# The scan stage's order of work: the next block's u, B and convolution chain moved ahead of their steps

## Chip, cores and metric

The kernel runs on one core of a Trainium2 chip. Its time is the device time of one execution in microseconds, the median of several runs.

## What is computed

The input is x of 4 images, 128 channels, 64 by 64 pixels, in float32. A first layer (layer norm, attention over the 4096 pixels with four heads, projection, a two-layer network with gelu) is followed by a second, which the change is about:

```python
y = conv3x3(x) + conv_b                       # 128 channels
seq = y.reshape(B * H * W, 8, 16)             # each pixel row of 128 is 8 tokens of 16
xi, z = split(seq @ in_proj.T)                # 32 wide each
xc = silu(causal_conv4(xi) + conv1d_b)
dt, Bm, Cm = split(xc @ x_proj.T, [1, 17])    # 1, 16, 16 wide
dt = softplus(dt @ dt_proj.T + dt_proj_b)
dA  = exp(dt[..., None] * A)                  # 32 x 16 states
dBx = dt[..., None] * Bm[:, :, None, :] * xc[..., None]
for t in range(8):                            # the scan over 8 tokens
    h = dA[t] * h + dBx[t]
    ys[t] = sum_n(h * Cm[t])
ym = (ys + D * xc) * silu(z)
out = ym @ out_proj.T
return x + silu(group_norm(out))              # over the image
```

The reshape of y takes 128 neighbouring values of the image memory as one sequence. The kernel walks an image in eight blocks of 512 pixels of all 128 channels.

## The kernel before, in words

The program loops over the four images. For each it makes the first layer and then the scan stage: `mblocks` runs eight blocks S of 512 pixels, the first and the last written out, the six between in a loop of two bodies (`par` 0 and 1, so that buffers alternate). All five engines have an order written out by hand; they meet by semaphores only. An engine runs its list strictly in that order, so a wait holds up all that stands behind it.

In a block, the scan has steps t = 1 to 7 (t = 0 is only the inputs). A step is:

- TensorE `decay_rates(S, par, t)`, L679: eight recorded matmuls give dt times A in four PSUM banks. For t = 1 it waits until step 7's product of the block before has read those banks, for others until the sum of step t - 1 has.
- ScalarE `decays(S, t)`, L985: two exponentials in place.
- VectorE `decayed`, L1242: two products (a pair each 1024 wide) of decay and state; then `added`, L1251, two sums with the inputs; then `inputs(S, par, t + 1)`, L1227, two products of u and B that fill the next state slot. `gate`, L1267, follows after steps 1 and 5 for the block before. Step 7 has no sum: its input's part of y goes through `direct`.
- GpSimd `times_c`, L1387, two products of a state with C, once the next step has read the state, and `fold`, L1393, which halves it. After its products of step 4 it makes dt and u of the next block (`dt_u`, L1372, L1374).

Beside the steps of block S, TensorE and ScalarE prepare block S + 1 (the "front": `conv` L603, `turn` L614, `xi_half` L623, `z_pair` L633, `dt_half` L639, `c_columns` and `b_columns` L646, `turn_u` L667) and finish block S - 1 (`sum_4567`, `sum_23`, `sum_1` at L712, `direct` L692 and L696, `turn_y` L735, `out_project` L745). The front goes through two PSUM banks, 6 and 7, in the fixed order of `FRONT`, with a ScalarE read (`conv_rows` L942, `turned_rows` L945, `silus` L949 and L955 with two table loads, `dt_parts` L964 and L965, `soft_dt` L970 and L972, `c_rows` L976, `u_rows` L980, `gated_rows` L992, `out_rows` L995) between each product and the next one in that bank. B's columns have bank 5, y's sums bank 4.

Waits that matter here: `b_columns(S + 1)` waits for all inputs of S (`s_dbx`). `turn_u(S + 1, 0)` waits for GpSimd's u (`s_u`) and for ScalarE's read of C. `c_columns` waits for the read of the first dt bank. `direct(S, 0)` waits for VectorE's gate of S - 1's second half (`s_gate`). `inputs(S, 6)` and the gate wait for `sum_4567(S - 1)`. `inputs(S + 1, 0)` waits for B's columns and for the first half of u. `sum_4567(S, lo, hi)` takes columns lo to hi of eight.

Of the kernel before, what the change touches and what calls it, by code (L numbers as in the profile page):

```python
# [102 lines left out]
L, F, E, ST_N, DCONV = 8, 16, 32, 16, 4  # L103
# [6 lines left out]
FOLDED = ST_N // 2  # L110
# [11 lines left out]
def build(nc, x_in, consts_in, raw_in, out, B):  # L122
# [7 lines left out]
    with ExitStack() as ctx:  # L130
# [234 lines left out]
        def _(pe):  # L365
# [19 lines left out]
            with pe.Fori(0, B) as b:  # L385
# [210 lines left out]
                def conv(S, lo, hi):  # L596
                    M = M0 + S
                    if lo == 0:
                        pe.wait_ge(s_fr, M * len(FRONT) + 1)
                        pe.wait_ge(s_br, back_read(M - 3, "y1"))  # L600
                    for n in range(lo, hi):
                        rows = x2[:, ds(8 * S + n // 3, 8), n % 3:n % 3 + SIDE]
                        mm = nc.tensor.matmul(ps[:, BANK["conv"], :].rearrange("p (r w) -> p r w", r=8),  # L603
                                              w("conv")[:, 128 * n:128 * n + 128], rows,
                                              start=(n == 0), stop=(n == 8))
                    if hi == 9:
                        mm.then_inc(s_fw, 1)
# [62 lines left out]
                def decay_rates(S, par, t):  # L670

                    M = M0 + S
                    if t == 1:
                        pe.wait_ge(s_dt, START + M + 1)
                        pe.wait_ge(s_mul, START + M * 14)
                    else:
                        pe.wait_ge(s_add, M * 12 + 2 * (t - 1))
                    for r in range(RB):
                        mm = nc.tensor.matmul(ps[:, r, :], dtT[32 * r:32 * r + 32, par, 128 * t:128 * t + 128],  # L679
                                              negA[32 * r:32 * r + 32, :, :].rearrange("p n e -> p (n e)"),  # L680
                                              start=True, stop=True)
                        if r % 2 == 1:
                            mm.then_inc(s_da, 1)
# [34 lines left out]
                def sum_23(S, par, lo, hi):  # L718
                    sum_states(S, (2, 3), par, lo, hi)
# [4 lines left out]
                def sum_4567(S, par, lo, hi):  # L724
                    sum_states(S, (4, 5, 6, 7), par, lo, hi)
# [38 lines left out]
                def scan_block(S, par, first, last):  # L764
                    other = 1 - par
                    decay_rates(S, par, 2)
                    if not last:
                        conv(S + 1, 0, 6)
                    decay_rates(S, par, 3)
                    if not last:  # L770
                        conv(S + 1, 6, 9)
                    if not first:
                        direct(S - 1, other, 1)
                        sum_4567(S - 1, other, 0, 1)
                    if not last:
                        turn(S + 1)
                    decay_rates(S, par, 4)
                    if not first:
                        sum_4567(S - 1, other, 1, 2)
                    if not last:  # L780
                        for n in range(2):
                            xi_half(S + 1, n)
                        for n in range(2):
                            z_pair(S + 1, n)
                    if not first:
                        sum_4567(S - 1, other, 2, 3)
                    decay_rates(S, par, 5)
                    if not last:
                        for n in range(2):
                            dt_half(S + 1, other, n)  # L790
                    if not first:
                        sum_4567(S - 1, other, 3, FOLDED)
                    decay_rates(S, par, 6)
                    if not last:
                        c_columns(S + 1, other)
                    if not first:
                        turn_y(S - 1, 0, not last)
                    direct(S, par, 0)
                    sum_23(S, par, 0, 2)
                    decay_rates(S, par, 7)  # L800
                    if not last:
                        for n in range(2):
                            turn_u(S + 1, n)
                        b_columns(S + 1, other)
                        decay_rates(S + 1, other, 1)
                    sum_23(S, par, 2, 4)
                    if not first:
                        turn_y(S - 1, 1, not last)
                    sum_23(S, par, 4, FOLDED)
                    sum_1(S, par)  # L810
                    if not first:
                        out_project(S - 1, not last)
# [15 lines left out]
        def _(act):  # L828
# [20 lines left out]
            with act.Fori(0, B) as b:  # L849
# [157 lines left out]
                def scan_block(S, par, first, last):  # L1007
                    other = 1 - par
                    decays(S, 2)
                    decays(S, 3)  # L1010
                    if not last:
                        conv_rows(S + 1)
                        turned_rows(S + 1)
                    decays(S, 4)
                    if not last:
                        silus(S + 1, other)
                    decays(S, 5)
                    if not last:
                        dt_parts(S + 1)
                        soft_dt(S + 1)  # L1020
                    decays(S, 6)
                    if not last:
                        c_rows(S + 1, other)
                    if not first:
                        gated_rows(S - 1, 0)
                    decays(S, 7)
                    if not last:
                        u_rows(S + 1, other)
                    if not last:
                        decays(S + 1, 1)  # L1030
                    if not first:
                        gated_rows(S - 1, 1)
                        out_rows(S - 1)
# [22 lines left out]
        def _(dve):  # L1056
# [20 lines left out]
            with dve.Fori(0, B) as b:  # L1077
# [196 lines left out]
                def scan_block(S, par, first, last):  # L1274
                    other = 1 - par
                    for t in STEPS:
                        decayed(S, par, t)
                        if t < L - 1:
                            added(S, par, t)
                        if t < L - 2:  # L1280
                            inputs(S, par, t + 1)
                        if t == 1 and not first:
                            gate(S - 1, other, 0)
                        if t == 5 and not first:
                            gate(S - 1, other, 1)
                    if not last:
                        inputs(S + 1, other, 0)
                        inputs(S + 1, other, 1)
                        dots(S + 1, other)
                mblocks(dve, scan_block)  # L1290
# [243 lines left out]
```

## Time and profile before

| | us |
|---|---|
| median of 3 runs | 6269.59 |
| lowest and highest | 6264.61, 6281.25 |
| the profiled execution's own time | 6289.48 |
| its span | 6287.7 |

| engine | busy us | share |
|---|---|---|
| TensorE, matmuls | 5677.9 | 90% |
| TensorE, weight loads | 2177.8 | 35% |
| VectorE | 4583.1 | 73% |
| ScalarE | 3486.5 | 55% |
| GpSimd | 4906.2 | 78% |

The mean granted clock of TensorE is 0.940 of full. These shares are means over stages: the attention has other limits than the scan, so a block of the scan is read by itself. Times in rows are counted from the first instruction.

### The profile page before, as it was taken

To read this page: it belongs to the slowest core of one execution; us is meant where nothing else is said; L and a number is where in the kernel's file an instruction comes from. 1 tells how busy PE (TensorE), PEld (TensorE's weight loads), DVE (VectorE), ACT (ScalarE), POOL (GpSimd) and SP (SyncE) were. 2 spreads that over 40 slices of the span, in tenths; PEclk is the share of its full clock that TensorE was granted. 3 is DMA by queue.
4 is the path that set the end of the run, shared out by engine and by line. 5 is a ranking of instruction groups with operands and counts; after the bars stand their busy time and mean duration, and the time that the engine had idled before them with its cause. 6 is when DMAs were issued, how large, how long until landed. Compare 5 with 4: busy or idle time off the path is not lost. (4 is left out here: it accounts for less than half of the span.)

```text
span 6287.7 us, 108245 instructions
## 1 busy us (share of the span) xinstructions
PE 5677.9 (90%) x30160; PEld 2177.8 (35%) x30160; DVE 4583.1 (73%) x6368; ACT 3486.5 (55%) x3958; POOL 4906.2 (78%) x2409
## 2 busy tenths in 40 slices
PE   7999998787799999888779999988978999998886
PEld 2222222455222222245422222234542222222554
DVE  6777772886677777288667777728866777772886
ACT  4666665453466666545346666654534666665453
POOL 5888884788488888478848888847884888884887
PEclk9999999898899999989889999998988999999897
DMA  3000000000300000000030000000002000000000
GB/s 69 0 0 0 0 0 1 1 0 0 68 0 0 0 0 0 1 1 0 0 68 0 0 0 0 0 1 1 0 4 64 0 0 0 0 0 1 1 0 14
DMA packets 34769, 46.82 MB, mean 7 GB/s; under 512 B 5664, under 2 KB 30368, under 8 KB 34464
## 3 DMA queue, kind: packets, MB, share of 16 engines
q1 hardware_dynamic: 34592, 44.53, 3.1%
q8 instruction: 102, 1.67, 0.1%
q14 instruction: 75, 0.61, 0.0%
HBM read 10.70 MB, written 8.39 MB: 3 GB/s over the span
## 5 line engine op out<-in xcount | busy, mean ns | idle before, releaser
L1116 DVE TENSOR_REDUCE arena<-ps 128x1 f32<-128x512 f32 x3840 | 2496.8, 688 | 652.4 <-PE ps L441 650.3
L884 ACT ACTIVATE arena<-ps 128x1024 f32<-128x1024 f32 x2048 | 2094.8, 1024 | 1337.6 <-PE ps L451 1305.4
L1345 POOL TENSOR_TENSOR arena<-arena 128x1024 f32<-128x1024 f32 x640 | 1507.4, 2355 | 478.4 <-ACT arena L884 241.0
L1349 POOL TENSOR_TENSOR arena<-arena 128x1024 f32<-128x1024 f32 x640 | 1509.7, 2359 | 50.2
L466 PE MATMUL ps<-arena 128*32 128x512 f32 x8192 | 1490.7, 606 | 31.1 <-POOL arena L1349 30.6
L469 PE MATMUL ps<-arena,cst 128*32 128x512 f32 x2816 | 1473.0, 606 | 0.0
L441 PE MATMUL ps<-arena 96*128 (+1 forms) x3840 | 1386.3, 384 | 21.2 <-DVEq L1135 18.7
L451 PE MATMUL ps<-arena 98*128 (+1 forms) x4096 | 1232.7, 383 | 5.4 <-DMA arena<-arena 3.5
L1387 POOL TENSOR_TENSOR arena<-arena 128x1024 f32<-128x1024 f32 x448 | 848.1, 1915 | 220.2 <-DVE ps L1242 213.5
L441 PEld LDWEIGHTS ps<-arena 96*128 (+1 forms) x3840 | 369.8, 96 | 1458.7 <-issue 585.1
L985 ACT ACTIVATE ps<-ps 128x1024 f32<-128x1024 f32 x448 | 431.2, 1006 | 686.6 <-PE ps L679 686.3
L1227 DVE TENSOR_TENSOR arena<-arena,ps 128x1024 f32<-128x1024 f32 x448 | 522.6, 1214 | 146.5 <-ACT arena L980 110.6
L451 PEld LDWEIGHTS ps<-arena 98*128 (+1 forms) x4096 | 374.9, 98 | 564.2 <-issue 304.0
L1393 POOL TENSOR_TENSOR arena<-arena 128x1024 f32<-128x1024 f32 x224 | 528.4, 2359 | 15.4
L1242 DVE TENSOR_TENSOR ps<-ps,arena 128x1024 f32<-128x1024 f32 x384 | 453.5, 1227 | 98.6 <-ACT ps L985 88.1
L679 PE MATMUL ps<-negA,arena 32*128 32x512 f32 x1792 | 307.4, 760 | 240.4 <-DVE arena L1251 232.5
L712 PE MATMUL ps<-arena,cst 128*128 128x256 f32 (+2 forms) x1792 | 464.5, 406 | 23.1 <-POOL arena L1393 23.1
L1251 DVE TENSOR_TENSOR arena<-ps,arena 128x1024 f32<-128x1024 f32 x384 | 450.4, 1215 | 0.0
L466 PEld LDWEIGHTS ps<-arena 128*32 128x32 f32 x8192 | 212.8, 108 | 578.3 <-issue 523.8
L712 PEld LDWEIGHTS ps<-arena,cst 128*128 128x128 f32 x1792 | 314.5, 203 | 164.8 <-issue 114.2
L603 PE MATMUL ps<-x,cst 128*128 (+1 forms) x576 | 298.6, 670 | 4.1 <-DVE x L1208 4.1
L1372 POOL TENSOR_TENSOR arena<-arena 128x1024 f32<-128x1024 f32 x32 | 75.5, 2361 | 208.9 <-ACT arena L972 208.9
(125 smaller groups left out, 4838.5 us busy)
## 6 DMA issues: line engine op xcount, KB each, us to landing
arena<-arena SPq DMA_DIRECT2D x192, 128.0 KB, 3.6
x<-x_in SPq DMA_DIRECT2D x16, 512.0 KB, 7.8
out<-arena SPq DMA_DIRECT2D x16, 512.0 KB, 7.0
arena<-arena SPq DMA_DIRECT2D x256, 1.0 KB
cst<-consts_in SPq DMA_DIRECT2D x1, 2064.5 KB, 7.6
arena<-raw_in SPq DMA_DIRECT2D x1, 192.0 KB, 7.7
```

The lines of the kernel that those rows point to most:

```text
L441: nc.tensor.matmul(ps[:, bank, :], qst[0:96, ds(j * TC + m // NCH * 128, 128)], kst[0:96, ds(head + m % NCH * TC, TC)], start=True, stop=T ...
L451: mm = nc.tensor.matmul(ps[:, ST + 2 * (u % 2) + t, :], kst[0:98, ds(head + (2 * u + t) * 128, 128)], qst[0:98, ds(j * TC, TC)], start=Tru ...
L466: nc.tensor.matmul(ps[32 * t:32 * t + 32, OB, :], v_block(h, k), p32[:, k // 2 % NB, TC * (k % 2):TC * (k % 2) + TC], start=(r == 0), stop ...
L469: mm = nc.tensor.matmul(ps[96:128, OB, :], w("ones"), acc[:, g % ACCS, TC * (r % 2):TC * (r % 2) + TC], start=(r == 0), stop=tail)
L712: mm = nc.tensor.matmul(to.rearrange("p (s q e) -> p s q e", s=k, q=RB), w("ident"), of, start=False, stop=(n == FOLDED - 1 and ts != (2, ...
L884: nc.scalar.activation(p32[:, u % NB, :], src, ACT.Exp, scale=SCALE).then_inc(s_p32, 1)
L1116: nc.vector.tensor_reduce(mx[:, m:m + 1], ps[:, bank, :], AX.X, ALU.max).then_inc(s_red, 1)
L1227: nc.vector.tensor_tensor(rows_n_e(states(t, par, pair)), over_n(us[:, par, :], t, pair), over_e(ps[:, BB, :], t, pair), ALU.mult).then_in ...
L1345: nc.gpsimd.tensor_tensor(acc[:, g % ACCS, :], p32[:, u % NB, :], p32[:, (u + 1) % NB, :], ALU.add).then_inc(s_pair, 1)
L1349: nc.gpsimd.tensor_tensor(acc[:, g % ACCS, :], acc[:, g % ACCS, :], p32[:, (u + 2) % NB, :], ALU.add).then_inc(s_acc, 1)
L1387: nc.gpsimd.tensor_tensor(of, of, over_e(csb[:, par, :], t, pair), ALU.mult).then_inc(s_hc, 1)
L1393: nc.gpsimd.tensor_tensor(half[:, :, 0, :], half[:, :, 0, :], half[:, :, 1, :], ALU.add).then_inc(s_fold, 1)
```

## The change

TensorE's order is rearranged in the block: seven taps of the convolution instead of six run ahead of the rates of step 3; `turn` goes ahead of the first column of `sum_4567`, `xi_half` ahead of the rates of step 4; of `sum_4567`, columns 1 to 4 follow step 4's rates ahead of `z_pair`, and 5 to 7 follow `dt_half`; `c_columns` goes ahead of step 6's rates; `b_columns` and then `turn_u` go from behind step 7's rates to ahead of them; one more column of `sum_23` goes ahead of them too. ScalarE's `u_rows` goes ahead of `decays(S, 7)`. VectorE makes `inputs(S + 1, other, 0)` after the sum of step 6, ahead of the product of step 7, instead of after it.

```diff
                     decay_rates(S, par, 2)
                     if not last:
-                        conv(S + 1, 0, 6)
+                        conv(S + 1, 0, 7)
                     decay_rates(S, par, 3)
                     if not last:
-                        conv(S + 1, 6, 9)
+                        conv(S + 1, 7, 9)
                     if not first:
                         direct(S - 1, other, 1)
+                    if not last:
+                        turn(S + 1)
+                    if not first:
                         sum_4567(S - 1, other, 0, 1)
                     if not last:
-                        turn(S + 1)
+                        for n in range(2):
+                            xi_half(S + 1, n)
                     decay_rates(S, par, 4)
                     if not first:
-                        sum_4567(S - 1, other, 1, 2)
-                    if not last:
-                        for n in range(2):
-                            xi_half(S + 1, n)
+                        sum_4567(S - 1, other, 1, 5)
+                    if not last:
                         for n in range(2):
                             z_pair(S + 1, n)
-                    if not first:
-                        sum_4567(S - 1, other, 2, 3)
                     decay_rates(S, par, 5)
                     if not last:
                         for n in range(2):
                             dt_half(S + 1, other, n)
                     if not first:
-                        sum_4567(S - 1, other, 3, FOLDED)
+                        sum_4567(S - 1, other, 5, FOLDED)
+                    if not last:
+                        c_columns(S + 1, other)
                     decay_rates(S, par, 6)
-                    if not last:
-                        c_columns(S + 1, other)
                     if not first:
                         turn_y(S - 1, 0, not last)
                     direct(S, par, 0)
-                    sum_23(S, par, 0, 2)
-                    decay_rates(S, par, 7)
-                    if not last:
+                    sum_23(S, par, 0, 3)
+                    if not last:
+                        b_columns(S + 1, other)
                         for n in range(2):
                             turn_u(S + 1, n)
-                        b_columns(S + 1, other)
+                    decay_rates(S, par, 7)
+                    if not last:
                         decay_rates(S + 1, other, 1)
-                    sum_23(S, par, 2, 4)
+                    sum_23(S, par, 3, 5)
                     if not first:
                         turn_y(S - 1, 1, not last)
-                    sum_23(S, par, 4, FOLDED)
+                    sum_23(S, par, 5, FOLDED)
...
                         gated_rows(S - 1, 0)
+                    if not last:
+                        u_rows(S + 1, other)
                     decays(S, 7)
-                    if not last:
-                        u_rows(S + 1, other)
...
                         if t < L - 2:
                             inputs(S, par, t + 1)
+                        elif t == L - 2 and not last:
+                            inputs(S + 1, other, 0)
...
                     if not last:
-                        inputs(S + 1, other, 0)
                         inputs(S + 1, other, 1)
                         dots(S + 1, other)
```

## Rows read from the trace of the kernel before

**Rows 1.** The page, its first part: busy time, share of the span, instructions

```profile
PE 5677.9 (90%) x30160; PEld 2177.8 (35%) x30160; DVE 4583.1 (73%) x6368; ACT 3486.5 (55%) x3958; POOL 4906.2 (78%) x2409
```

**Rows 2.** Busy time by stretch, one block; then TensorE's clock, DMA share, GB/s

```profile
1219.10:1273.80 54.70, 48.81 (x294) 31.85 (x293) 46.74 (x44) 25.62 (x35) 48.17 (x25) 0.87 0.00 1
```

**Rows 3.** VectorE in order of time (start, us, what): m1 of blocks 0, 1, 7

```profile
1110.66 2.36 DVE L1242 TENSOR_TENSOR ps<-ps,arena 128x1024 f32<-128x1024 f32 x2
...
1166.57 2.36 DVE L1242 TENSOR_TENSOR ps<-ps,arena 128x1024 f32<-128x1024 f32 x2
...
1491.42 2.36 DVE L1242 TENSOR_TENSOR ps<-ps,arena 128x1024 f32<-128x1024 f32 x2 [0.19 <-issue]
```

**Rows 4.** VectorE in order of time, block 4 and the product before it

```profile
1321.97 2.36 DVE L1242 TENSOR_TENSOR arena<-ps,arena 128x1024 f32<-128x1024 f32 x2 [2.43 <-ACT ps L985]
...
1330.85 2.35 DVE L1242 TENSOR_TENSOR ps<-ps,arena 128x1024 f32<-128x1024 f32 x2
...
1352.39 2.36 DVE L1242 TENSOR_TENSOR ps<-ps,arena 128x1024 f32<-128x1024 f32 x2
...
1360.41 2.37 DVE L1242 TENSOR_TENSOR ps<-ps,arena 128x1024 f32<-128x1024 f32 x2 [1.14 <-ACT ps L985]
...
1368.31 2.35 DVE L1242 TENSOR_TENSOR ps<-ps,arena 128x1024 f32<-128x1024 f32 x2
...
1375.35 2.36 DVE L1242 TENSOR_TENSOR arena<-ps,arena 128x1024 f32<-128x1024 f32 x2 [2.43 <-ACT ps L985]
```

**Rows 5.** TensorE in order of time, the same block

```profile
1325.59 2.09 PE L679 MATMUL ps<-negA,arena 32*128 32x512 f32 x8
...
1336.13 1.14 PE L679 MATMUL ps<-negA,arena 32*128 32x512 f32 x8
1337.20 5.42 PE L603 MATMUL ps<-x,cst 128*128 x12
...
1350.09 1.14 PE L679 MATMUL ps<-negA,arena 32*128 32x512 f32 x8 [0.65 <-DVE arena L1251]
...
1352.22 1.96 PE L623 MATMUL ps<-arena,cst 128*32 128x128 f32 x64
1355.24 1.99 PE L633 MATMUL ps<-cst,arena 128*128 128x256 f32 x8 [1.06 <-ACT arena L949]
...
1360.92 4.48 PE L712 MATMUL ps<-arena,cst 128*128 128x256 f32 x20
...
1372.97 1.14 PE L679 MATMUL ps<-negA,arena 32*128 32x512 f32 x8 [2.15 <-DVE arena L1251]
1374.05 1.09 PE L667 MATMUL ps<-cst,arena 128*128 128x128 f32 x8
1374.98 1.90 PE L646 MATMUL ps<-cst,arena 128*128 128x64 f32 x16
```

**Rows 6.** ScalarE in order of time, the same block

```profile
1349.48 0.60 ACT L945 ACTIVATE arena<-ps 128x512 f32<-128x512 f32 x1 [1.73 <-PE ps L614]
1351.27 1.93 ACT L985 ACTIVATE ps<-ps 128x1024 f32<-128x1024 f32 x2 [1.19 <-PE ps L679]
```

**Rows 7.** Busy time by stretch, columns as in rows 2: two low and a high

```profile
1321.00:1331.00 10.00, 10.00 (x41) 7.82 (x40) 7.52 (x9) 5.03 (x7) 9.84 (x6) 0.50 0.00 0
1331.00:1370.00 39.00, 36.79 (x250) 24.62 (x250) 37.13 (x34) 22.22 (x29) 34.00 (x18) 1.00 0.00 0
1389.10:1392.40 3.30, 3.30 (x5) 1.25 (x5) 3.30 (x4) 1.93 (x2) 3.29 (x3) 0.53 0.00 0
1392.50:1396.50 4.00, 4.00 (x13) 1.69 (x15) 4.00 (x5) 0.00 (x0) 3.92 (x3) 0.98 0.00 0
```

**Rows 8.** TensorE in order of time, blocks 1 and 2, low clock

```profile
1171.24 2.09 PE L679 MATMUL ps<-negA,arena 32*128 32x512 f32 x8 [3.97 <-DVE arena L1251]
...
1268.14 3.51 PE L646 MATMUL ps<-cst,arena 128*128 128x64 f32 x16
```

**Rows 9.** GpSimd in order of time, the second of the two products of `dt_u`

```profile
1368.17 2.38 POOL L1374 TENSOR_TENSOR arena<-arena 128x1024 f32<-128x1024 f32 x1
```

More of the change, by code:

```diff
@@ L767, in scan_block @@
                     if not last:
-                        conv(S + 1, 0, 6)
+                        conv(S + 1, 0, 7)
                     decay_rates(S, par, 3)
                     if not last:
-                        conv(S + 1, 6, 9)
+                        conv(S + 1, 7, 9)
                     if not first:
                         direct(S - 1, other, 1)
-                        sum_4567(S - 1, other, 0, 1)
                     if not last:
                         turn(S + 1)
-                    decay_rates(S, par, 4)
                     if not first:
-                        sum_4567(S - 1, other, 1, 2)
+                        sum_4567(S - 1, other, 0, 1)
                     if not last:
@@ L782, in scan_block @@
                             xi_half(S + 1, n)
+                    decay_rates(S, par, 4)
+                    if not first:
+                        sum_4567(S - 1, other, 1, 5)
+                    if not last:
                         for n in range(2):
                             z_pair(S + 1, n)
-                    if not first:
-                        sum_4567(S - 1, other, 2, 3)
                     decay_rates(S, par, 5)
@@ L791, in scan_block @@
                     if not first:
-                        sum_4567(S - 1, other, 3, FOLDED)
-                    decay_rates(S, par, 6)
+                        sum_4567(S - 1, other, 5, FOLDED)
                     if not last:
                         c_columns(S + 1, other)
+                    decay_rates(S, par, 6)
                     if not first:
@@ L798, in scan_block @@
                     direct(S, par, 0)
-                    sum_23(S, par, 0, 2)
+                    sum_23(S, par, 0, 3)
+                    if not last:
+                        b_columns(S + 1, other)
+                        for n in range(2):
+                            turn_u(S + 1, n)
                     decay_rates(S, par, 7)
                     if not last:
-                        for n in range(2):
-                            turn_u(S + 1, n)
-                        b_columns(S + 1, other)
                         decay_rates(S + 1, other, 1)
-                    sum_23(S, par, 2, 4)
+                    sum_23(S, par, 3, 5)
                     if not first:
                         turn_y(S - 1, 1, not last)
-                    sum_23(S, par, 4, FOLDED)
+                    sum_23(S, par, 5, FOLDED)
                     sum_1(S, par)
@@ L1025, in scan_block @@
                         gated_rows(S - 1, 0)
-                    decays(S, 7)
                     if not last:
                         u_rows(S + 1, other)
+                    decays(S, 7)
                     if not last:
```

## The prediction

> **What bounds the kernel now.** The page comes first: no engine is full over the span, TensorE is busiest at 90% [rows 1], so the bound has to be looked for by stage. The stretches come next: in one block of the scan stage (54.7 us) VectorE is busy 46.7, GpSimd 48.2, TensorE 48.8 us, the last partly at half clock [rows 2]. Nobody is full, so a chain with gaps bounds it. The starts of the block's first product are 1110.66 (block 0), 1166.57 (block 1) and 1491.42 (block 7) [rows 3]: block 0 lasts 55.9 us, and blocks 1 to 6 last 54.14 us each on average; seven blocks are 381 us of the quarter of the span, 1572, that an image takes. The three later images show the same periods within 0.4 us; so there are 28 passages from one block to the next, 24 of them of the steady kind.
>
> I call mN the start of VectorE's product of step N (L1242) and TN the start of TensorE's rates of step N (L679). In one block m1 is at 1330.85, m4 1352.39, m5 1360.41, m6 1368.31, m7 1375.35; the m7 before it is at 1321.97 [rows 4]. A step is rates, 1.18 us later ScalarE's exponential, 1.12 later the product (T4 1350.09, exponential 1351.27, m4 1352.39) [rows 4 to 6], 4.6 us of product and sum (two rows of 2.36), then the next rates. That is 6.97 us; VectorE fills it with product, sum and inputs, 6.8. Where a step takes longer, something is late: m5 by 1.14 (exponential), m6 by about half a microsecond (the inputs of step 6 wait for TensorE's sums, 7.90 from m5 to m6 against 7.4 of work), m7 by 2.43 [rows 4]. The last is structural: no inputs stand ahead of the seventh product. At the block's start u and B are late too.
>
> **TensorE's clock** comes in. It is idle 2.15 us before T7 [rows 5]; after such a wait the granted clock is 0.50 in 1321 to 1331, and 1.00 in 1331 to 1370 [rows 7]. That is 1.2 against 2.4 GHz. B's columns take 3.51 us at the low level and 1.90 at the high, rates 2.09 and 1.14 [rows 5, 8]. A microsecond of low clock thus costs busy TensorE half a microsecond.
>
> **The change, part by part.** No instruction is added or removed, and no DMA is moved; SP's queue has nothing in this stage. Four things move. I replay one steady block in microseconds after mN.
>
> (a) m2 to m3. The convolution runs seven of its nine taps before T3. Six taps (12 matmuls) take 5.42 [rows 5], 0.45 a matmul, so seven end 7.4 after T2, where the sum of step 2 is ready at 6.97. Interval 7.4 (before: 6.96 with a high clock, up to 8.6 with a low one during the taps).
>
> (b) m3 to m4. The xi products now stand ahead of T4, behind a chain: two taps (done at T3+2.9), bias on ScalarE (0.7, to 3.8), turn behind the direct term (0.6, to 4.6), copy (0.60 [rows 6], to 5.2), with one sum on TensorE meanwhile, then up to 1.96 for xi [rows 5]: T4 is T3+7.2, against 6.97. Interval 7.2. The price is 0.2, because the removed wait (xi behind T4) becomes one in front of it.
>
> (c) m4 to m5. ScalarE runs exponential, table load, silus of xi, then waits for z, two silus, table load, exponential. From T4 to m5 that is 10.32 [rows 4, 5], and z waits 1.06 for the first silu [rows 5]. Four sums instead of one now stand ahead of z, from T4+1.07, at 0.9 each (20 matmuls, five sums, 4.48) [rows 5]: T4+4.6, while the silu allows z at T4+5.15. Hidden; if a sum were 0.15 longer each, z would slip. T5 comes earlier by 0.9, but the exponential waits for the table. Interval 8.0, no gain.
>
> (d) m5 to m6. After dt only three sums instead of five; they end near m5+2.2. Columns of C, moved ahead of T6, need 1.84 and the first dt half read (m5+2.0): they end at m5+4.1, and the sum of step 5 at m5+4.6. Inputs 6 wait no longer. VectorE does product, sum, inputs (three times 2.27) and gate 0.6: 7.4 against 7.9.
>
> (e) m6 to m7, the point of the change. TensorE reaches the direct term (L692) at about m6-1.3, but that waits for the gate, which ends at m6; it was busy with C's columns there before. From m6+0.15: direct 1.1, three sums of steps 2 and 3 at 0.49 each, B's columns 1.84, turn of u 0.95 (1374.05 to 1374.98 [rows 5]), so T7 is m6+5.5, where the sum of step 6 is ready at 4.6. GpSimd has u ready at m5+10.1, that is m6+2.7 [rows 4, 9]; its own order is not touched. ScalarE copies u's first half by m6+5.7, VectorE does the first inputs until m6+8.0, and the exponential allows m7 at 7.8. Interval 8.0 against 7.04. Queued behind the two u turns on TensorE are T7 and all that follows; behind the u copies on ScalarE the exponential, which has 0.5 to spare.
>
> (f) m7 to m2. VectorE has one pair of inputs (2.27) less here: product 2.27, inputs 2.27, dots 0.5. But TensorE now has nothing between rates 7 (ending m6+6.6) and the next T1, which waits for product 7 (m7+2.3 = m6+10.3): it is idle 3.7 us where it worked on u and B. The nearest row is T2 of block 1: after 3.97 us of idle time its rates take 2.09, the low level [rows 8]; the other wait of that length in the image, 4.2 us in block 0, was followed by it too. So I take it low from about T1 on. T1 is m7+2.3, the exponential 2.1 later, m1 at m7+5.6. The tail of sums, y's turn and out projection lasts 10.54 from T1 to T2 with 5.4 us of low clock in it (1325.59 to 1336.13, low until 1331) [rows 5, 7], TensorE setting T2; less 2.7 for the clock, less one sum 0.49, it is 7.35 at the high clock. **How much low clock falls on this tail is the unknown.** Below it is bounded by none (then VectorE sets m2 at m7+13.0, which holds up to 2.1 us), above by the 10 us of 1321 to 1331. I take 5.4, the amount of that same tail. m2 is m7+2.3+7.35+2.7+2.3 = 14.65. Before it was 8.9 to m1 here [rows 4], 7.9 to 10.0 elsewhere, and 7.4 to 7.9 more to m2.
>
> Sum: 14.65+7.4+7.2+8.0+7.4+8.0 = 52.65 against 54.14, 1.5 less in six blocks, 8.9 an image. Block 0 has no earlier block's sums: by the same steps it gets 0.6 shorter (C's columns fill a wait, u and B lengthen the way to T7). In block 7 only m1 to m2 changes, 9.05 against 7.9, 1.1 more. An image gains 8.4, four gain 33 us (8.9-1.1+0.6, times four). The profiled execution's own time is 6289.5, the median 6269.6, so 20 us under it; the saving is the same share in both: 6256 there, **6237 us** as median.
>
> The Trainium skill, "TensorE: Matmul & The Clock Gate", section "HAM oscillation — how this bites in real kernels", says that a loop whose every turn has a wait long enough starts each turn at the half clock and pays for it every time. The trace agrees for this kernel's waits of about 4 us. It speaks against this change: by it each block has its drop, which the sum holds as 2.7 us a block; were the change free of it, the sum would be 46 us lower.
>
> **The rivals.**
> 1. The low clock is short or lies mostly in the wait: m2 at m7+13.0, 1.65 less in 28 blocks, 46 us: 6191. For it: 1389.1 to 1392.4 was low and the clock back right behind it [rows 7]. Against: half-empty stretches of small matmuls stayed low for 10. Chance 0.15.
> 2. The low clock covers the whole tail: 10 us, 2.3 more in 28 blocks, 64 us: 6301, slower. It decides from 8 us of low clock a block on. For it: 1321 to 1331. Against: the tail begins with dense sums, and during such sums the clock came back in that block. Chance 0.10.
> 3. TensorE's new wait before the direct term (1.4 us, with sparse turns around it) brings a drop under B's columns (1.6 more [rows 5, 8]), u's turn (at half the clock 0.9 more) and some of the direct term (0.2): 2.7 in 28 blocks, 76 us: 6313, slower. It decides from a wait of about 2 us on: the waits of 1.06 before z never had a drop behind them, those of 2.15 mostly had [rows 5, 7]. Chance 0.10.
> 4. The change doesn't win what it says: u arrives too late (GpSimd or ScalarE slip by a microsecond, or the convolution's chain delays T4 by 1 and not 0.2), the first inputs simply push m7. Each such microsecond costs 28 us: 6265. Chance 0.17.
>
> **Numbers.** The forecast has 0.48, with its own range 6210 to 6262. Faster by over 0.3% (under 6251; about what a measurement can tell from no change): 0.43 of it and rival 1, 0.58. Within: 0.05 of it and rival 4, 0.22. Slower: rivals 2 and 3, 0.20. Range 6187 to 6298: it takes in rival 1 nearly, 4, and the milder half of 2 and 3.
>
> **What would show it.** VectorE's idle time before product 7 falls from 2.43 to about 1 at the first inputs, and product 7 follows without a wait. Idle time of TensorE before T1 is 3.7 us, with the clock at 0.50 behind it in nearly all blocks, and none before T7. m7 to m2 is about 14.7, m6 to m7 8.0, m5 to m6 7.4, m4 to m5 unchanged 8.0. The prediction is wrong if T4 or T7 is later than 0.3 and 1 us after the sum before it, if B's columns take over 3 us, or if the tail from T1 to T2 is far from 10 us.

## The result and the profile after

| | before | changed |
|---|---|---|
| median, us | 6275.42 (4 runs) | 6225.89 (4 runs) |
| lowest and highest | 6264.61, 6283.14 | 6223.28, 6234.41 |
| profiled execution, its span | 6289.48, 6287.7 | 6227.61, 6225.8 |
| mean granted clock | 0.940 | 0.948 |

The ratio to before is 0.9925 (95% interval 0.9905 to 0.9945). It is faster by 0.75%, inside the range, 11 us under the forecast of 6237.

The page's first part has the same work as [rows 1]; TensorE is busy 51 us less, with the same number of instructions, since fewer of them run at half clock:

```profile
PE 5627.2 (90%) x30160; PEld 2153.6 (35%) x30160; DVE 4578.9 (74%) x6368; ACT 3487.6 (56%) x3958; POOL 4904.5 (79%) x2409
```

Busy time by stretch (length, then TensorE, its weight loads, VectorE, ScalarE, GpSimd; then the granted clock), m1 of block 0 to m1 of block 7 in the first image. Before:

```profile
1110.66:1491.42 380.76, 330.06 (x1980) 208.27 (x1981) 331.75 (x308) 189.53 (x239) 329.79 (x165) 0.90 0.00 0
```

Changed:

```profile
1111.59:1476.80 365.21, 312.33 (x1957) 195.65 (x1958) 330.88 (x307) 188.46 (x238) 326.62 (x164) 0.94 0.00 0
```

VectorE and GpSimd do the same work in 15.6 us less, four times 62 us: the whole of the profiled difference, and all of it in the scan. The same stretches, as the products' starts give them, sum to 1522 and 1460 us over four images. (The profiled execution of before, 6289 us, is on the slow side of its kernel's runs, so the medians differ by 50 and not 62.)

VectorE in order of time in the changed kernel, block 4, answering to [rows 4] (product L1243, sum L1252, inputs L1228):

```profile
1351.19 2.36 DVE L1243 TENSOR_TENSOR ps<-ps,arena 128x1024 f32<-128x1024 f32 x2 [1.14 <-ACT ps L986]
...
1358.59 2.35 DVE L1243 TENSOR_TENSOR ps<-ps,arena 128x1024 f32<-128x1024 f32 x2
1360.85 2.34 DVE L1252 TENSOR_TENSOR arena<-ps,arena 128x1024 f32<-128x1024 f32 x2
1364.24 2.35 DVE L1228 TENSOR_TENSOR arena<-arena,ps 128x1024 f32<-128x1024 f32 x2 [1.05 <-ACT arena L981]
1366.51 2.35 DVE L1243 TENSOR_TENSOR arena<-ps,arena 128x1024 f32<-128x1024 f32 x2
1368.77 2.34 DVE L1228 TENSOR_TENSOR arena<-arena,ps 128x1024 f32<-128x1024 f32 x2
...
1372.24 2.37 DVE L1243 TENSOR_TENSOR ps<-ps,arena 128x1024 f32<-128x1024 f32 x2 [0.61 <-ACT ps L986]
...
1381.72 2.36 DVE L1243 TENSOR_TENSOR ps<-ps,arena 128x1024 f32<-128x1024 f32 x2 [2.00 <-ACT ps L986]
```

The wait of 2.43 ahead of product 7 is gone; the first inputs stand there and wait 1.05 for u's copy. But a new wait of 2.00 has come before the next m2. TensorE shows why, same block, answering to [rows 5]:

```profile
1355.86 1.14 PE L679 MATMUL ps<-negA,arena 32*128 32x512 f32 x8 [0.54 <-DVE arena L1252]
1356.93 0.66 PE L735 MATMUL ps<-cst,arena 128*128 128x128 f32 x4
1358.72 1.16 PE L692 MATMUL ps<-cst,arena 128*128 128x128 f32 x8 [1.13 <-DVE arena L1268]
...
1361.24 1.90 PE L646 MATMUL ps<-cst,arena 128*128 128x64 f32 x16
1362.97 1.04 PE L667 MATMUL ps<-cst,arena 128*128 128x128 f32 x8
1363.94 1.14 PE L679 MATMUL ps<-negA,arena 32*128 32x512 f32 x8
1369.00 2.09 PE L679 MATMUL ps<-negA,arena 32*128 32x512 f32 x8 [3.92 <-DVE arena L1243]
...
1379.40 1.14 PE L679 MATMUL ps<-negA,arena 32*128 32x512 f32 x8
```

T1 comes after 3.92 us of waiting, at half clock, and T2 10.4 later, behind the tail. The stretches in, behind and after the wait:

```profile
1365.10:1369.00 3.90, 0.00 (x0) 0.03 (x1) 3.90 (x5) 1.93 (x2) 3.82 (x3) 0.93 0.00 0
1369.00:1375.00 6.00, 6.00 (x19) 3.79 (x20) 5.35 (x7) 2.52 (x3) 5.92 (x4) 0.50 0.00 0
1375.20:1413.00 37.80, 35.66 (x230) 20.64 (x229) 33.85 (x32) 21.89 (x28) 33.01 (x18) 1.00 0.00 0
```

Here is the whole of it, in averages over the 24 steady blocks (1 to 6 of each image), worked out from the starts of products and rates in order of time; "clock" is that of the first image's m1 to m1 stretch:

| kernel | m1-m2 | m2-m3 | m3-m4 | m4-m5 | m5-m6 | m6-m7 | m7-m1 | block | block 0 | clock | us |
|---|---|---|---|---|---|---|---|---|---|---|---|
| before | 7.69 | 7.83 | 6.98 | 8.02 | 7.88 | 7.06 | 8.66 | 54.12 | 55.82 | 0.90 | 6275 |
| forecast for changed | 9.05 | 7.4 | 7.2 | 8.0 | 7.4 | 8.0 | 5.6 | 52.65 | 55.3 | | 6237 |
| changed | 8.39 | 7.23 | 7.28 | 8.02 | 7.40 | 7.96 | 5.61 | 51.88 | 53.64 | 0.94 | 6226 |
| core only | 8.83 | 6.97 | 6.98 | 8.02 | 7.88 | 7.63 | 5.60 | 51.90 | 56.72 | 0.92 | 6243 |
| all but the core | 7.77 | 8.73 | 7.28 | 8.02 | 7.40 | 7.06 | 7.62 | 53.87 | 55.66 | 0.92 | 6268 |
| changed, inputs behind | 7.42 | 7.25 | 7.28 | 8.02 | 7.40 | 7.77 | 7.61 | 52.74 | 55.36 | 0.93 | 6247 |
| before, wait filled | 7.56 | 7.50 | 6.97 | 8.02 | 7.88 | 7.03 | 7.61 | 52.57 | 57.55 | 0.95 | 6245 |
| changed, wait filled | 7.42 | 7.23 | 7.28 | 8.02 | 7.40 | 7.96 | 5.34 | 50.64 | 53.94 | 0.97 | 6187 |
| changed, sums in the wait | 7.73 | 8.81 | 7.28 | 8.02 | 7.40 | 7.96 | 5.34 | 52.53 | 52.54 | 0.94 | 6231 |
| changed, C behind T6 | 8.67 | 7.23 | 7.28 | 8.02 | 7.72 | 11.65 | 5.76 | 56.32 | 58.59 | 0.88 | 6352 |
| the same, wait filled | 8.54 | 7.22 | 7.28 | 8.02 | 7.40 | 8.31 | 5.69 | 52.45 | 54.35 | 0.93 | 6234 |
| B first | 7.46 | 8.27 | 7.28 | 8.02 | 7.40 | 7.03 | 5.34 | 50.80 | 55.28 | 0.94 | 6196 |
| balanced | 7.44 | 7.06 | 6.97 | 8.02 | 7.40 | 7.06 | 5.34 | 49.29 | 56.92 | 0.96 | 6172 |
| balanced, block 0 mended | 7.46 | 7.16 | 6.98 | 8.02 | 7.40 | 7.07 | 5.34 | 49.41 | 53.80 | 0.97 | 6163 |

The ratios below are to the kernel before, measured beside each kernel. Its median there was 6272 us beside four of them (core only, all but the core, and the first two with a wait filled) and 6282 beside the other experiments, against 6275 in the result, so differences of under some 10 us between two entries of the last column are not told by them; the profiled blocks are the finer measure.

Against before, the changed kernel gains 3.05 us at m7 to m1, 0.60 at m2 to m3 and 0.48 at m5 to m6, and pays 0.90 at m6 to m7, 0.70 at m1 to m2 and 0.30 at m3 to m4.

### The profile page after: what moved, and what is told of

It is laid out like the page before. It is cut to its first block and busy times, and to the rows that moved or that the text cites. A ratio compares the mean times of both kernels' runs of the same rounds, so it can differ in the third digit from the quotient of the medians.

```text
span 6225.8 us, 108245 instructions
## 1 busy us (share of the span) xinstructions
PE 5627.2 (90%) x30160; PEld 2153.6 (35%) x30160; DVE 4578.9 (74%) x6368; ACT 3487.6 (56%) x3958; POOL 4904.5 (79%) x2409
## 3 DMA queue, kind: packets, MB, share of 16 engines
HBM read 10.70 MB, written 8.39 MB: 3 GB/s over the span
## 5 line engine op out<-in xcount | busy, mean ns | idle before, releaser
L1228 DVE TENSOR_TENSOR arena<-arena,ps 128x1024 f32<-128x1024 f32 x448 | 524.0, 1210 | 139.0 <-ACT arena L981 139.0
L1243 DVE TENSOR_TENSOR ps<-ps,arena 128x1024 f32<-128x1024 f32 x384 | 453.6, 1227 | 119.8 <-ACT ps L986 118.7
L712 PE MATMUL ps<-arena,cst 128*128 128x256 f32 (+2 forms) x1792 | 477.9, 418 | 28.2 <-POOL arena L1395 28.2
L1252 DVE TENSOR_TENSOR arena<-ps,arena 128x1024 f32<-128x1024 f32 x384 | 449.9, 1212 | 0.0
L712 PEld LDWEIGHTS ps<-arena,cst 128*128 128x128 f32 x1792 | 328.0, 211 | 180.1 <-issue 119.5
L603 PE MATMUL ps<-x,cst 128*128 (+1 forms) x576 | 269.0, 614 | 4.1 <-DVE x L1209 4.1
```

Of the source, the lines that this page charges most:

```text
L712: mm = nc.tensor.matmul(to.rearrange("p (s q e) -> p s q e", s=k, q=RB), w("ident"), of, start=False, stop=(n == FOLDED - 1 and ts != (2, ...
L1228: nc.vector.tensor_tensor(rows_n_e(states(t, par, pair)), over_n(us[:, par, :], t, pair), over_e(ps[:, BB, :], t, pair), ALU.mult).then_in ...
```

## Experiments: which part of the change gains

**The core alone.** From the kernel before:

```diff
-                    decay_rates(S, par, 7)
                     if not last:
+                        b_columns(S + 1, other)
                         for n in range(2):
                             turn_u(S + 1, n)
-                        b_columns(S + 1, other)
+                    decay_rates(S, par, 7)
+                    if not last:
                         decay_rates(S + 1, other, 1)
...
+                    if not last:
+                        u_rows(S + 1, other)
                     decays(S, 7)
-                    if not last:
-                        u_rows(S + 1, other)
...
+                        elif t == L - 2 and not last:
+                            inputs(S + 1, other, 0)
...
                     if not last:
-                        inputs(S + 1, other, 0)
                         inputs(S + 1, other, 1)
```

> The kernel before with only the core of the change: B's columns and the turn of u ahead of the seventh step's rates, u's copies ahead of the seventh exponential, the next block's first inputs ahead of the seventh product. The convolution, xi, z, the sums of steps 4 to 7 and the columns of C stay where they were. Theory 1 (the gain is VectorE's wait before product 7, now filled): m6 to m7 7.8 us, m7 to m2 about 14.5, the rest of the block as before (7.0, 7.0, 8.0, 7.9), period about 52.3 against 54.1 before and 51.9 with the whole change; so 40 to 50 us of the stage's 62 are kept, some 6235. Theory 2 (the gain comes from the other moves, which fill waits of TensorE and free the inputs of step 6): the period stays above 53.5, 6260 or more.

Ratio 0.9948 (0.9932 to 0.9964), 6242.54 us; steady block 51.90, as short as the whole change's 51.88. Every interval is within 0.2 of what the replay said (m7 to m2 14.43, m6 to m7 7.63). What the core lacks against the whole is block 0, 56.7 against 53.6, at m6 to m7 (11.3 against 7.5). TensorE in block 0 of the core-only kernel: C's columns and the direct term run at the low clock behind T6 (3.67 and 2.02 us), and B's columns and the turn of u have to stand behind them:

```profile
1147.18 2.09 PE L679 MATMUL ps<-negA,arena 32*128 32x512 f32 x8 [4.76 <-DVE arena L1252]
1149.20 3.67 PE L646 MATMUL ps<-cst,arena 128*128 128x64 f32 x16
1152.67 2.02 PE L692 MATMUL ps<-cst,arena 128*128 128x128 f32 x8
...
1155.93 1.90 PE L646 MATMUL ps<-cst,arena 128*128 128x64 f32 x16
```

With the whole change C's columns run inside that wait. The two kernels differ by 3.1 us in each of the four blocks 0, 12 us in all, and by 17 in the medians (14 by the ratios). So the core alone has 0.52% of the 0.75%.

**All but the core**: the changed kernel with that diff undone.

> The changed kernel with its core taken back: B's columns, the turn of u, u's copies and the first inputs come behind step 7 again; the other moves stay. Theory 1: m5 to m6 7.4 (0.5 less), m2 to m4 0.3 to 0.6 more, T7 unchanged, period 53.6 to 54.2, so within 15 us of the kernel before, 6255 to 6275. Theory 2: most of the gain is here, period under 52.7, 6235 or less.

Ratio 0.9989 (0.9975 to 1.0003), 6268.32 us: no change that can be told. The inputs of step 6 no longer wait (7.40), as replayed, and m7 to m1 is shorter by 1.04 (7.62); m2 to m3 gave back 0.90 (8.73 against 7.83) and m3 to m4 0.30. The drops of the clock have moved: behind the wait before T7 one of the six steady blocks of the first image has one, where before five had; and in all six the clock is low from 3 to 6 us after m1 on, under the convolution, where before two of six had none there. The wait before T7 is 1.8 us and not 2.15, the one before T2 2.7 on average in these blocks and not 1.8. That the one sum more ahead of T7 and the one fewer behind T1 bring this is argued, not shown. Theory 2 falls.

**VectorE's order alone put back**: the changed kernel with the first inputs behind product 7.

```diff
-                        elif t == L - 2 and not last:
-                            inputs(S + 1, other, 0)
...
                     if not last:
+                        inputs(S + 1, other, 0)
                         inputs(S + 1, other, 1)
```

> The changed kernel with VectorE's order of before alone: the next block's first inputs behind the product of step 7. TensorE's and ScalarE's orders stay as changed. Theory 1 in its plain form (the gain is VectorE's wait before product 7 being filled): the 2.27 us of inputs are paid again in each block, period 54.1, 28 times 2.3 is 63 us more, about 6285. Replayed from the changed kernel's rows (theory T): product 7 then follows its exponential, m6 to m7 7.7 instead of 7.96; T1, its wait of 3.7 us and the low tail keep their distance from product 7, so that T2 comes 0.3 earlier, while VectorE reaches m2 at m7+14.7 instead of 14.0; period about 52.4, 0.5 us a block and 10 to 20 us more than changed, about 6240: TensorE's tail, not VectorE, sets the passage, and u and B being ready is the gain.

Ratio 0.9951 (0.9934 to 0.9968), 6247.18 us, 21 over the changed kernel; block 52.74. Theory 1 in its plain form falls: the 2.27 us of inputs cost 0.86 a block, not 2.3. VectorE waits 3.12 for the exponential before product 7 now, and behind that product it works without a wait (m7 to m1 7.61, where before had 8.66 with waits of up to 1.75 us for B's columns at the low clock). B's new place isn't what removed that wait: all but the core, and the kernel before with its wait filled (below), have 7.62 and 7.61 with B's columns behind T7, where these mostly run at the high clock. VectorE, that kernel:

```profile
1367.71 2.36 DVE L1243 TENSOR_TENSOR arena<-ps,arena 128x1024 f32<-128x1024 f32 x2 [3.12 <-ACT ps L986]
1369.99 4.61 DVE L1228 TENSOR_TENSOR arena<-arena,ps 128x1024 f32<-128x1024 f32 x4
```

What B and u ahead of T7 bring by themselves is read against all but the core, which differs in these two and u's copies alone: 52.74 against 53.87. m2 to m3 is shorter by 1.48 and m1 to m2 by 0.35, m6 to m7 longer by 0.71. TensorE has its long wait ahead of T1 now (3.7 us). In the steady blocks of the first image it waits at most 1.3 ahead of T2, and in five of these six the low clock falls on the tail and not on the convolution; there it costs little, as VectorE sets m2 (m1 to m2 7.42).

So of the 2.24 us a block, in this order of adding, 0.25 come from all but the core (54.12 to 53.87), 1.13 from B and u ahead of T7 (to 52.74), and 0.86 from the inputs' place (to 51.88). The last takes 2.00 off m7 to m1 and puts 0.97 on m1 to m2, where TensorE's tail now sets m2.

## Experiments: what the clock takes

**The wait before T1 filled.** In the changed kernel, with a helper `zeros(4)` ahead of `decay_rates(S + 1, other, 1)`; x2's first row holds zeros, so it adds nothing to y's sums:

```diff
+                def zeros(n):
+                    for _ in range(n):
+                        nc.tensor.matmul(ps[0:64, YB, :], x2[:, 0, 0:64], w("conv")[:, 0:TC], start=False, stop=False)
```

> The changed kernel with four matmuls of a zero weight (128x64 zeros, 512 columns, added to y's bank) in TensorE's new wait between the seventh rates and the next block's first; they are 3.6 us of work in a wait of 3.92. If the low clock behind that wait sets the block's start (theory C): low clock vanishes from the scan but for its edges, T1 to m1 is 2.3 to 2.7 and not 3.3, m7 to m2 falls from 14.0 to 12.5 to 12.8, 35 to 40 us less than the changed kernel, about 6190. If the tail behind T1 is hidden anyway (theory H): the clock is high and the time the same within 8 us. If the zeros end after the seventh product (too long for the wait), T1 comes later than 2.5 us after m7 and the gain is smaller by 28 times that.

6187.06 us, ratio to before 0.9859 (0.9836 to 0.9882), so 39 us less than the changed kernel with more work in it. TensorE, and the granted clock over blocks 2 to 6:

```profile
1311.74 3.65 PE L702 MATMUL ps<-cst,x 128*64 128x512 f32 x8
1315.73 1.14 PE L679 MATMUL ps<-negA,arena 32*128 32x512 f32 x8 [0.34 <-DVE arena L1249]
```

```profile
1216.00:1469.00 253.00, 239.80 (x1526) 149.87 (x1526) 237.56 (x223) 138.00 (x177) 241.22 (x121) 1.00 0.00 0
```

The rates are back at 1.14 and the tail no longer sets m2 (7.42 is VectorE's own work). The new wait had eaten 1.24 us a block, by the low clock on step 1's rates (0.27 at m7 to m1) and on the tail (0.97 at m1 to m2). Theory C holds: m7 to m2 is 12.76, as expected, and the time 6187. One of its figures is partly off: T1 to m1 is 2.5 to 2.8 in five of an image's seven passages and 3.2 and 3.4 in the other two, at the high clock too (on average 2.83, and 3.10 in the changed kernel).

**The same in the kernel before**: `zeros(2)` behind `sum_23(S, par, 0, 2)`.

> The kernel before with two such zero matmuls (1.8 us) in its wait of 2.15 us before the seventh rates. The scan's low clock fell from 308 us to 192 us by the change, so a rival to theory 1 is that the change gained by the clock alone (116 us of low clock are worth up to 58 us). By it this kernel, with the order of before, gains 40 us or more: 6235. By theory 1 the order counts and the clock gives a part only: B's columns and the tail at the high clock make m7 to m2 15.3 and not 16.4 at most, and the wait of 2 us before T2 takes over as the place where the clock falls, so 10 to 30 us less than before.

Ratio 0.9961 (0.9946 to 0.9977), 6244.86 us. The clock alone is worth 27 us there: each steady block is 1.55 shorter, and each block 0 is 1.7 longer: TensorE had no wait before T7 there, so the zeros come on top. Against the rival that the change gained by the clock alone: with both waits filled the orders still differ by 1.93 us a block (52.57 and 50.64). So the order makes most of the 2.24 and the clock (0.90 to 0.94 in the stage) the smaller part. The split isn't sharp, since filling doesn't clear all low clock in the kernel before.

**Real work in the wait.** In the changed kernel, sums 3 to 7 of steps 2 and 3 and y's second turn ahead of T1:

```diff
-                    if not last:
-                        decay_rates(S + 1, other, 1)
                     sum_23(S, par, 3, 5)
                     if not first:
                         turn_y(S - 1, 1, not last)
                     sum_23(S, par, 5, FOLDED)
+                    if not last:
+                        decay_rates(S + 1, other, 1)
```

> The changed kernel with real work in the wait before T1: the sums 3 to 7 of steps 2 and 3 and y's second turn (2.9 us) run ahead of the next block's first rates instead of behind them. If only the wait before T1 counts: like the zeros, 28 times 1.3, about 6190. If waits move: behind T1 only 3.4 us of tail are left, so TensorE waits some 2.7 us before T2, the clock falls there and is low under the convolution; m7 to m2 is 12.5 but m2 to m3 8 to 9 instead of 7.2, and the time is 6205 to 6225, little under the changed kernel.

Ratio 0.9922 (0.9904 to 0.994), 6231.19 us: nothing gained, where the zeros gained 39, and a little over the 6205 to 6225 that were expected. m7 to m2 fell by 0.9, and m2 to m3 rose by 1.6. TensorE:

```profile
1323.02 1.99 PE L745 MATMUL ps<-cst,arena 128*128 128x64 f32 x16 [0.60 <-ACT arena L993]
1326.51 1.46 PE L679 MATMUL ps<-negA,arena 32*128 32x512 f32 x8 [1.49 <-DVE arena L1252]
1327.90 7.61 PE L603 MATMUL ps<-x,cst 128*128 x14
```

The wait has moved to T2, split in 0.60 and 1.49, and the convolution takes 7.61 instead of 6.28. A third wait, of 1.13, stands ahead of T1, 7 us before. The clock fell behind these waits in all six steady blocks of the first image, as it mostly did behind one of 2 elsewhere; the replay had expected one of 2.7.

**C's columns alone put back** behind T6:

```diff
-                    if not last:
-                        c_columns(S + 1, other)
                     decay_rates(S, par, 6)
+                    if not last:
+                        c_columns(S + 1, other)
```

> The changed kernel with C's columns behind the rates of step 6 again, and nothing else. The core alone had steady blocks as short as the whole change (51.90 and 51.88), and block 0 longer by 3.1 us, all of it at m6 to m7 (11.3 against 7.5). If C's columns are the cause, as they no longer use block 0's long wait before T6: block 0's m6 to m7 10.5 to 11.5, steady blocks within 0.2, 12 us an execution, 6238. If another of the moves is (xi ahead of T4, the sums): block 0 stays at 7.5 and 6226.

Ratio 1.0118 (1.0092 to 1.0145), 6351.94 us: 126 us more than the changed kernel, and slower than before. Block 0 came out a little over what was expected (m6 to m7 11.9); the steady blocks, expected within 0.2, took 56.32. TensorE in block 2:

```profile
1258.58 1.83 PE L679 MATMUL ps<-negA,arena 32*128 32x512 f32 x8 [2.27 <-DVE arena L1252]
1260.35 3.67 PE L646 MATMUL ps<-cst,arena 128*128 128x64 f32 x16
```

and in block 3, where as long a wait had no drop behind it:

```profile
1313.93 1.14 PE L679 MATMUL ps<-negA,arena 32*128 32x512 f32 x8 [2.29 <-DVE arena L1252]
1315.00 2.00 PE L646 MATMUL ps<-cst,arena 128*128 128x64 f32 x16
```

Block 2 has m6 to m7 11.30, block 3 8.31, with the same instructions. Of the 24 steady blocks 20 have the drop. This is rival 3 of the prediction, at another wait of the same path.

**That wait filled**: the same kernel with two zero matmuls into C's bank ahead of T6, behind a wait for the first dt read (C's columns overwrite them).

> The kernel with C's columns alone put back behind step 6's rates took 6352, 56.3 us a steady block: TensorE then waits 2.27 us before T6, the clock falls, and B's columns, u's turn and step 7 run low (m6 to m7 11.65 instead of 7.96). Here two zero matmuls (1.8 us, into C's bank before C's columns) fill that wait, all else equal. If the low clock is the cause: m6 to m7 8.3, period 52.2 to 52.6, block 0 partly (its wait is 4 us), about 6240. If the order itself is (C's columns queued ahead of the direct term): m6 to m7 stays above 10 and the time above 6320.

Ratio 0.9927 (0.991 to 0.9944), 6233.99 us. m6 to m7 is 8.31 in the steady blocks, the block 52.45, both as expected. 118 us come back by 1.8 us of useless work a block: the low clock was the cause, the order itself costs 0.35.

## Experiments: a better order

**B's columns first**: they wait for step 6's inputs only, not for the gate.

```diff
                     if not first:
                         turn_y(S - 1, 0, not last)
+                    if not last:
+                        b_columns(S + 1, other)
                     direct(S, par, 0)
-                    sum_23(S, par, 0, 3)
                     if not last:
-                        b_columns(S + 1, other)
                         for n in range(2):
                             turn_u(S + 1, n)
                     decay_rates(S, par, 7)
+                    sum_23(S, par, 0, FOLDED)
                     if not last:
                         decay_rates(S + 1, other, 1)
-                    sum_23(S, par, 3, 5)
                     if not first:
                         turn_y(S - 1, 1, not last)
-                    sum_23(S, par, 5, FOLDED)
```

> The changed kernel with B's columns in the wait for the gate, ahead of the direct term (they wait for the inputs of step 6 only), then the direct term, the turn of u, T7, and all eight sums of steps 2 and 3 in the wait before T1. Replayed: T7 at m6+4.7 instead of 5.4, m6 to m7 7.1 instead of 7.96; that term is worth 28 times 0.85, 24 us. The wait before T1 is filled (3.9 of 3.7 us), the one before T2 is about 2 us: if it brings low clock under the convolution, period 50.3 and 6190; if not, 49.6 and 6165. If GpSimd's u (ready at m6+2.7) or the copies set the first inputs, m6 to m7 stays above 7.5.

Ratio 0.986 (0.9842 to 0.9879), 6195.84 us. m6 to m7 7.03, as replayed; low clock under the convolution in four of six blocks of the first image (m2 to m3 8.27 on average, 6.96 where it didn't fall). This is the worse of the two cases that were expected (50.80 a block for 50.3).

**Balanced**: that order, and besides

```diff
-                        conv(S + 1, 0, 7)
+                        conv(S + 1, 0, 6)
...
                     decay_rates(S, par, 4)
                     if not first:
-                        sum_4567(S - 1, other, 1, 5)
+                        sum_4567(S - 1, other, 1, 2)
+                    if not last:
+                        for n in range(2):
+                            xi_half(S + 1, n)
+                    if not first:
+                        sum_4567(S - 1, other, 2, 3)
                     if not last:
                         for n in range(2):
                             z_pair(S + 1, n)
+                    if not first:
+                        sum_4567(S - 1, other, 3, 4)
                     decay_rates(S, par, 5)
...
                     decay_rates(S, par, 7)
-                    sum_23(S, par, 0, FOLDED)
+                    sum_23(S, par, 0, 5)
                     if not last:
                         decay_rates(S + 1, other, 1)
                     if not first:
                         turn_y(S - 1, 1, not last)
+                    sum_23(S, par, 5, FOLDED)
```

with `turn` behind the first sum as before, xi's products no longer ahead of T4, four sums behind dt, and C's columns behind T6.

> As the one with B's columns first, with the other parts that the runs showed to cost put back: six taps ahead of T3, xi behind T4 (0.6 us a block in the steps 2 to 4), C's columns behind T6, the sums of steps 4 to 7 spread in the waits for xi's silu and z, and the sums of steps 2 and 3 split five ahead of T1 and three behind, so that no wait of TensorE is over 1.5 us. Replayed intervals from m1: 7.4, 7.0, 7.0, 8.0, 7.4, 7.1, 5.1, period 49.0 against 51.9 of the changed kernel, 28 times 2.9 is 80 us: about 6150, clock high in all steady blocks. If GpSimd (48.2 us of work a block) becomes the bound, the period is 49.5 to 50.5 and its waits vanish; block 0 gets 3 us longer by C's columns.

Ratio 0.9827 (0.9809 to 0.9846), 6171.73 us. The clock over blocks 1 to 6 of the first image:

```profile
1169.24:1464.10 294.86, 265.39 (x1747) 167.34 (x1747) 283.90 (x264) 163.78 (x208) 285.62 (x143) 1.00 0.00 0
```

VectorE is busy 284 of 295 us and GpSimd 286: 49.29 a block is near both. It is 6172 and not 6150: block 0 takes 56.9 instead of 53.6 (13 us; C's columns again, as the next run shows), which was foreseen but not in the 6150, and the steady blocks 0.3 more than replayed. One wait is longer than the 1.5 us that were aimed at, the one before T2 in block 1, and yet the clock stayed at 1.00 behind it:

```profile
1173.91 1.14 PE L679 MATMUL ps<-negA,arena 32*128 32x512 f32 x8 [3.00 <-DVE arena L1255]
```

**Block 0 mended**: `c_columns` ahead of step 6's rates if `first`, else behind.

> The balanced order, with C's columns ahead of step 6's rates in block 0 only, where TensorE waits 4 us there with no earlier block's sums to do. Block 0's m6 to m7 falls from 12.2 to 7 to 8.5, steady blocks stay at 49.3: four times 4 to 5 us less, 6155. If the low clock stays over block 0 for other reasons (its other waits): 2 us a block 0 at most, 6164.

Ratio 0.9819 (0.9802 to 0.9835), 6163.42 us, the best version: 62 us under the changed kernel. The two intervals overlap, so the 8 us against the balanced one rest on block 0's own length, 53.8 against 56.9. m6 to m7 of block 0 is still 8.9, the low clock being there: 3.1 us less lies between the two alternatives, and the time at the weaker one.

## Why the prediction was right, point by point

- **m2 to m3** 7.4, measured 7.23: TensorE's queue of seven taps sets T3 (T2 to T3 7.28 in the rows of block 4). With a high clock VectorE alone would allow 6.97, which the core-only kernel has: the move costs 0.26. That the interval is still 0.6 shorter than before's 7.83 is the clock: the convolution of before was partly at the low level.
- **m3 to m4** 7.2, measured 7.28: xi ahead of T4 costs 0.3, as replayed.
- **m4 to m5** 8.0, measured 8.02: no gain, ScalarE's chain of two table loads. Right.
- **m5 to m6** 7.4, measured 7.40: the inputs of step 6 no longer wait.
- **m6 to m7** 8.0, measured 7.96; T7 at m6+5.39 (5.5). The new wait for the gate is 1.13 (1.4), and had no drop behind it in the steady blocks of the first image. Rival 3 didn't come true; C's columns put back behind T6 show what such a drop costs (2.27 us of waiting there, 126 us in all).
- **m7 to m2** 14.65, measured 14.00. The mechanism was right: 3.92 us of waiting (3.7), and low clock on the tail behind it in all 28 passages. The term that was mis-sized is the amount of it. Out of the steady blocks T1 to T2 was 9.40 on average and not 10.05, with 4.2 us of low clock in it (3.2 to 6.3) and not 5.4. It is 0.65 of the 0.77 a block by which the forecast was too high, 18 us of 28 passages.
- **Block 0** -0.6, measured -2.2: the replay had u and B lengthen its way to T7. With C's columns inside the wait, T7 came at m6+4.96, earlier than the 6.33 of before. 1.6 us too much in four blocks, 6 us.
- **Block 7** +1.1 at m1 to m2, measured +0.7 (8.67 against 7.93): the same tail, 1.5 us in four blocks.
- **The base**: the forecast saving was 33 us; the profiles say 62 and the medians 50. The terms above are 26 of the 29 us between 33 and 62; 12 of the 62 are in no median. That the time is only 11 us under the forecast is in part luck: the saving was 17 us larger than forecast, and the median of before came out 6 us over the 6270 that it was taken from.
- **Rivals**: 1 was partly true (the measured time lies between it and the forecast). 2 did not happen; 4 did not: GpSimd's u was in time.

That the clock would be lost at T1 was read off two waits of before, of 3.97 and 4.2; the zeros show it as cause, worth 39 us, near the 46 that the sum put on a freedom from it.

## What to carry to other kernels

Replay a hand-ordered block by its releasing rows: intervals of waits, hops and pitches gave five of six terms within 0.2 us, where busy shares gave none. When work is moved out of an engine's wait, ask what it leaves behind there: in these runs a wait of TensorE of some 2 us was mostly paid twice, the second time at half clock in whatever stood behind it; so spread the filling work until no wait is long, and look at the clock again. An engine's wait that is filled is worth only what the next engine in the chain lets through.

## What the runs showed of the hardware that was not expected

Two kernels that differ by the place of C's columns alone (sixteen recorded matmuls) differ by 126 us (6226 and 6352), and 1.8 us of zero matmuls a block bring 118 us back. Waits of equal length (2.27 and 2.29 us) had a drop of the granted clock from 1.00 to 0.50 behind them or not, in neighbouring blocks of one execution; waits of 1.13, 0.60 and 1.49 us within 9 us had one behind them as well, the one of 1.13 us ahead of the direct term in the changed kernel had none, and nor had one of 3.00 us in the balanced kernel. Counted over the steady blocks of all thirteen kernels, for waits of TensorE that began at full clock, the clock fell to 0.50 in the wait or within 4 us of its end at 8 of 731 waits of 0.5 to 1.25 us, 37 of 103 up to 1.75, 55 of 90 up to 2.25, 45 of 53 up to 3.25, and all 140 longer ones; so the length of one wait alone does not tell it. Zero weights kept the clock up as other matmuls do: 1.00 over 253 us.
